# Loading both halves of z by partitions over two DMA queues

**Profile.** The page is one execution under the profiler, slowest core; times in us unless marked ns, Lnnn a source line. Parts: engine busy times, 40 slices in busy tenths (PEclk is TensorE's granted clock), DMA queues, the critical chain, the costliest instruction groups (busy, mean ns, idle before and its releaser), DMA issues.

```text
span 45.2 us, 887 instructions; the slowest of 8 cores (44.4 to 45.2 us)
## 1 busy us (share of the span) xinstructions
PE 40.1 (89%) x330; PEld 18.0 (40%) x330; DVE 27.2 (60%) x79; ACT 33.7 (75%) x32; POOL 17.4 (38%) x28
## 2 busy tenths in 40 slices
PE   3999579994999999999999999998999999899710
PEld 3999356552561212232220316427122224186300
DVE  0035977499869999549899867800920550199430
ACT  2810044569799999999999999999999999930400
POOL 3993450299999499900000029890000000000000
PEclk9999999999999999999999999999999999999999
DMA  0392368000000000000000000000000000000042
GB/s 0 95 188 71 36 212 198 19 0 0 0 0 0 0 15 0 0 0 0 0 7 0 0 0 0 0 0 0 0 15 0 0 0 0 0 0 0 0 171 61
DMA packets 1011, 1.23 MB, mean 27 GB/s; under 512 B 112, under 2 KB 880, under 8 KB 1008
## 3 DMA queue, kind: packets, MB, share of 16 engines
q1 hardware_dynamic: 1008, 1.19, 10.9%
HBM read 0.93 MB, written 0.26 MB: 26 GB/s over the span
## 4 chain that ended last, share of the span: by engine, by line
ACT 43%; PE 28%; DVE 10%; DMA 7%; issue 5%; POOL 2%; SPq 1%; DVEq 0%
ACT probs L385 39%; PE bank L469 13%; DMA cols_z_sb<-cols_z 7%; PE bank L454 4%; PE bank L535 3%; PE bank L532 2%; ACT probs L377 2%; DVE msa_T L765 2%; DVE o_T L652 2%; POOL rstd L321 2%; PE bank L422 2%; ACT gate L389 2%; PE bank L527 1%; PE bank L482 1%; DVE bn L674 1%
## 5 line engine op out<-in xcount | busy, mean ns | idle before, releaser
L385 ACT ACTIVATE probs<-bank 128x1536 f32<-128x1536 f32 (+2 forms) x20 | 25.8, 1418 | 0.3 <-PE bank L454 0.3
L469 PE MATMUL bank<-probs,v_sb 128*32 128x512 f32 (+1 forms) x128 | 16.0, 577 | 0.0
L454 PE MATMUL bank<-q_st,k_st 32*128 32x512 f16 (+1 forms) x60 | 7.6, 370 | 0.1
L454 PEld LDWEIGHTS bank<-q_st,k_st 32*128 32x128 f16 x60 | 2.0, 90 | 13.3 <-ACT probs L385 11.8
L652 DVE STREAM_TRANSPOSE o_T<-bank 128x512 f32<-128x512 f32 (+2 forms) x5 | 3.0, 601 | 6.9 <-PE bank L469 6.9
L517 PE MATMUL bank<-const-float32-0.0 128*128 128x128 f32 x22 | 4.7, 397 | 0.8 <-PEq L859 0.8
L517 PEld LDWEIGHTS bank<-const-float32-0.0 128*128 128x128 f32 x22 | 4.5, 311 | 0.7 <-issue 0.7
L349 POOL TENSOR_TENSOR k_act<-k_relu 128x512 f32<-128x512 f32 x1 | 1.0, 1039 | 7.7 <-DVE k_relu L748 7.7
L469 PEld LDWEIGHTS bank<-probs,v_sb 128*32 128x32 f32 x128 | 2.6, 108 | 3.4 <-issue 3.1
L367 ACT ACTIVATE zn_T<-bank,cols_z_sb 128x128 f32<-128x128 f32 x2 | 0.9, 458 | 3.3 <-PE bank L527 3.3
L674 DVE BATCH_NORM_STATS2 bn<-cols_z_sb 128x6 f32<-128x128 f32 x4 | 1.0, 285 | 3.6 <-DMA cols_z_sb<-cols_z 3.6
(11 more groups left out here) (83 smaller groups left out, 54.9 us busy)
## 6 DMA issues: line engine op xcount, KB each, us to landing
w_sb<-w_rest SPq DMA_DIRECT2D x1, 384.0 KB, 3.2
out<-y_sb SPq DMA_DIRECT2D x1, 192.0 KB, 1.9
cols_z_sb<-cols_z SPq DMA_DIRECT2D x1, 136.0 KB, 2.3
cols_z_sb<-cols_z SPq DMA_DIRECT2D x1, 128.0 KB, 3.3
w_pair_sb<-w_first SPq DMA_DIRECT2D x1, 128.0 KB, 3.3
row_sb<-rows SPq DMA_DIRECT2D x1, 128.0 KB, 3.7
out<-y_sb SPq DMA_DIRECT2D x1, 64.0 KB, 1.7
```

The lines of the kernel that those rows point to most:

```text
L385: nc.scalar.activation(probs[:, at:at + n, wide], bank[:, first:first + n, wide], ACT.Exp, scale=EXP_SCALE, bias=-SHIFT).then_inc(s_probs, 1)
L454: mm = nc.tensor.matmul(bank[:, first + i, wide], k_st[own, g, tile(kt)], q_st[own, g, wide], start=True, stop=True)
L469: mm = nc.tensor.matmul(bank[CW * j:CW * (j + 1), at, wide], v_sb[:, kt, GH * g + j, :], probs[:, slot(GH * u + j), wide], start=kt == 0, ...
```

**Old kernel.**

| what | value |
|---|---|
| time, median of 3 runs | 46.99 us (46.48 to 48.46) |
| profiled execution, its own time | 46.99 us |
| its span, slowest core (core 3) | 45.2 us |
| spans of the 8 cores | 44.4 to 45.2 us; core 0: 44.9 us |
| granted TensorE clock, all cores | 0.993 to 1.0 |
| busy: TensorE / ScalarE / VectorE / GpSimd | 40.1 / 33.7 / 27.2 / 17.4 us |
| chain that ended last: ScalarE / TensorE / VectorE / DMA | 43% / 28% / 10% / 7% |
| loads, issue to landing: half 0 (136 KB) / half 1 (128 KB) / w_first (128 KB) | 2.3 / 3.3 / 3.3 us |

**Reference program.**

```python
xn  = layernorm(z)                                # z: 512 x 128 for each core
zn  = layernorm(xn) * ln_w + ln_b
q, k, v = split(zn @ W_qkv + b_qkv)               # 16 heads of 8
msa = softmax(q @ k.T / sqrt(8)) @ v              # each head, 512 x 512 scores
att = xn + msa @ W_proj + b_proj
xp  = shift_by_one_token(xn)
r   = sigmoid((mu_r * xn + (1 - mu_r) * xp) @ W_r)
kk  = square(relu((mu_k * xn + (1 - mu_k) * xp) @ W_k))
out = z + att + r * (kk @ W_v)
```

**Modification.** The tensor with the constants and z is loaded in four transfers rather than two: each half is cut by partitions, 0 to 63 issued by SyncE and 64 to 127 by ScalarE, each engine half 0 first. All four add 16 to the semaphore of their half, and whoever waits for a half waits for 32. ScalarE's two issues stand at the top of its program. The other loads are as they were.

```diff
+TO_HALF = C_ALL + HTILES * D
+LOWER = P // 2
...
         @block.sync
         def _(sp):
-            to_half = C_ALL + HTILES * D
-            sp.dma_start(cols_z_sb[:, 0:to_half], cols_z[:, 0:to_half]).then_inc(s_z[0], 16)
-            sp.dma_start(cols_z_sb[:, to_half:], cols_z[:, to_half:]).then_inc(s_z[1], 16)
+            sp.dma_start(cols_z_sb[0:LOWER, 0:TO_HALF], cols_z[0:LOWER, 0:TO_HALF]).then_inc(s_z[0], 16)
+            sp.dma_start(cols_z_sb[0:LOWER, TO_HALF:], cols_z[0:LOWER, TO_HALF:]).then_inc(s_z[1], 16)
             sp.dma_start(w_pair_sb[:, :, :].rearrange("p x d -> p (x d)"), w_first).then_inc(s_w_pair, 16)
-            sp.wait_ge(s_z[1], 16)
+            sp.wait_ge(s_z[1], 32)
             sp.dma_start(w_sb[:, :, :], w_rest).then_inc(s_w, 16)
...
         @block.scalar
         def _(act):
+            act.dma_start(cols_z_sb[LOWER:P, 0:TO_HALF], cols_z[LOWER:P, 0:TO_HALF]).then_inc(s_z[0], 16)
+            act.dma_start(cols_z_sb[LOWER:P, TO_HALF:], cols_z[LOWER:P, TO_HALF:]).then_inc(s_z[1], 16)
             skips_exact = act.mark_branch_hint_location()
-            act.wait_ge(s_z[0], 16)
+            act.wait_ge(s_z[0], 32)
...
             for i in range(2):
-                dve.wait_ge(s_z[i], 16)
+                dve.wait_ge(s_z[i], 32)
```

**Outcome.** The edit cost 5.4% of the run time.

| | before | after |
|---|---|---|
| time, median | 46.94 us (46.48 to 48.46, 6 runs) | 49.43 us (48.95 to 49.77, 6 runs) |
| ratio after / before | | 1.054, 95% interval [1.044, 1.063] |
| span of the slowest core | 45.2 us (core 3) | 47.5 us (core 6) |
| spans of the 8 cores | 44.4 to 45.2 us | 45.3 to 47.5 us |
| statistics of half 1 start, 8 cores | 3.71 to 4.48 us, median 3.98 us | 4.50 to 5.25 us, median 5.06 us |

The change makes the kernel 2.5 us slower.

A forecast was written before the change was run, and what follows sets the result against it. Bound by ScalarE's exponentials from 12 to 31 us, started by z's normalisation chain; 0.52 us plus 0 to 0.2 us on the slowest core, limited by other cores (0.3 us lead, 0.1 us gain), gave 0.4 us off: 46.6 us, range 46.0 to 47.3 us.

The forecast's parts named there:

- the chain through z's second half: On the slowest core, second half of z issued at 1.15 us, statistics at 4.48 us, sets ScalarE's exponentials at 12.01 us.
- only about 0.3 us of a 0.47 us lead reaches the end: Another core starts exponentials 0.47 us sooner, its span is 0.3 us shorter; so about 0.3 us of such a lead counts.
- Each queue has half as many rows before the second half: Loads of z: two queues carry 64 partitions of each half, so the second half lands well before 4 us.
- The first half up to 0.2 us sooner: Load of z's first half: landing sooner adds 0 to 0.2 us to the slowest core's gain of 0.52 us.
- Two issues on ScalarE of about 0.8 us ahead of the table load: Start of ScalarE: new issues cost about 0.8 us before its 1.28 us table load; nothing waits long.
- bounded a gain by idle times of VectorE and GpSimd: Before the second statistics: VectorE idle 0.52 us, GpSimd's first power ending at 4.84 us; these limit the gain.
- The way to the slower side that was named: Table load ahead of ScalarE's issues: they leave at about 2.1 us, halves complete 1.3 us later, 48.3 us; slower by over 2%: 0.13.

**Why the prediction was wrong.**

The main cause of the 2.5 us: **four transfers of z in place of two make its second half (half 1) complete later, and the longer wait lets TensorE run at half clock in the next stage.** On the slowest core the first part is 0.77 us (statistics of half 1 at 5.25 us, before 4.48 us), the second 1.34 us (6.63 us from there to the first exponentials, before 5.29 us). With TensorE's idle time filled by wider products of zeros and no load changed back, the time was 48.39 us instead of 49.43 us.

- **That the chain through z's second half sets when the exponentials start: right.** The slowest core's chain still goes through it, and what was lost there, 2.11 us, is there at the last small computation as 2.12 us. The estimate that only about 0.3 us of a 0.47 us lead reaches the end was too low: the delay passed through all the exponentials in full.
- **"Each queue has half as many rows before the second half", so half 1 lands well before 4 us: this is the step that failed.** It took landing time to go with the rows in front. The later of the two 64 KB parts took 3.1 to 3.9 us to land on the eight cores, where the 128 KB took 2.1 to 3.3 us, and the statistics of half 1 started at 4.50 to 5.25 us instead of 3.71 to 4.48 us. With the same cut on one queue they started at 5.13 to 5.91 us and the kernel took 49.93 us; with four transfers of all 128 partitions on one queue 5.06 to 5.90 us and 49.75 us; with two whole transfers on two queues 4.14 to 4.60 us and 48.16 us. On one queue the first half, now in two transfers, was late too (up to 5.09 us, before 3.30 us). In all three kernels with four transfers the data came late, and in the change itself the issues do not account for it: both parts of half 1 are issued less than 0.2 us later than the whole was before. So it is the number of transfers that costs, whatever the shape of the cut and the number of queues. The prediction counted bytes and rows, and gave the two added transfers no price but their issue. Of two queues, the Trainium skill, DMA: Bandwidth & Descriptors, "Issuing engines are not separate DMA queues", says that transfers started by different engines run on the same 16 DMA engines and interleave, and that only issue time is saved. The traces agree: with half 1 whole on the second queue, issued 0.4 us sooner, it was there by 3.96 us on every core (4.47 us before), and half 0 came 0.4 to 0.6 us later.
- **The first half up to 0.2 us sooner: wrong in sign.** Its statistics start at 3.27 to 4.18 us, before at 2.90 to 3.30 us.
- **Two issues on ScalarE of about 0.8 us ahead of the table load: mis-sized, without effect.** They take 0.58 and 0.84 us on the slowest core, so that the table load runs from 2.29 to 3.57 us and the bias copy waits for it; but ScalarE's next work comes at 6.96 us, and the copy is in no chain.
- **Clock: not thought of.** The prediction bounded a gain by idle times of VectorE and GpSimd and did not ask what a loss would do to TensorE. The kernel before fills this wait with products of zeros, and TensorE is idle for at most 0.83 us before its first turns. After the change TensorE was idle for 1.36 to 1.83 us on four cores, and on these the granted clock was 0.50 for a stretch between 7 and 12 us, on the slowest from 8 to 11 us. On a fifth core (span 46.5 us) the clock had not risen at all until 9.9 us. Two of those products fewer in the kernel before, its loads untouched, gave both again and 48.16 us.
- **The way to the slower side that was named, the table load coming ahead of ScalarE's issues and 48.3 us: did not happen.** ScalarE's issues leave at 0.72 and 1.34 us, ahead of the table load. The measured 49.43 us is above even the 48.3 us.

What stays open: why four transfers land later than two of the same bytes. No run separates a cost of each transfer on the DMA engines from the transfer of weights behind them, nor tells why half 1 comes early on some cores (4.50 us) and late on others (5.25 us). Idle time alone does not set the clock either: with two warm-up products more in the changed kernel, one core fell after 1.05 us of idle time and another kept its clock after 1.44 us; with four more, a core kept it after 1.51 us. What else counts is not shown.

**What to carry to other kernels.**

In a stage of a few microseconds, count transfers before bytes: cutting a load of 128 KB that is waited for as a whole gives the waiter the latest of more landings, and a second queue brought one half sooner only by bringing the other 0.4 to 0.6 us later. Ask of every delay ahead of TensorE whether its clock lives through the wait; warm-up products are tuned to a landing time, and here a load that moved by 0.8 us cost 2.1 us on the slowest core. When filling such a wait, try wider products before more instructions (with four more products of the usual width the program ended 4.2 us later here, with the same columns in wider ones it did not), and look at the slowest core, since one core in eight at half speed sets the time.

**What the runs showed of the hardware.**

- An issue of a transfer of 64 partitions took 0.55 to 0.60 us on SyncE, and 0.72 to 0.86 us for ScalarE's second one; one of 128 partitions took 0.38 to 0.43 us, though it has twice the rows. A whole transfer that follows transfers of 64 partitions took 0.56 to 0.59 us too (w_first, before 0.42 us).
- TensorE starts at half speed: the instructions of the products of zeros (128 columns) took 421 ns at first on every core and 273 ns later on those where the clock rose in time. On core 1 of the changed kernel they changed over at about 3.8 us, on core 0 TensorE stayed slow until 9.9 us.
- The mean granted clock does not show all slow products, as time before the clock first rises counts as full speed in it. In the kernel with two whole halves on two queues, core 6 ran its q and k products in 1.14 and 1.06 us (0.67 and 0.59 us elsewhere) with a clock row of 1.000, and was at 46.1 us, 0.8 us above the next slowest core. The lengths of like products tell more than the clock row.
- Four more warm-up products on TensorE (905 instructions in the program instead of 889) came with an end of the program in which SyncE waited 4.2 us for TensorE's sequencer; with the same filling in wider products it waited 0.2 us.
